# Token-row mixer kernel: another order of each engine's steps, by an urgency offset per step and chunk

### What is the reference?

```python
def layer0(x, mod):                      # layer 1 has the same frame
    h = _layernorm(x) * (1 + ca) + sa
    x = x + ga * mixer(h)                # L0: LRU scan + gelu MLP; L1: rmsnorm, scan, silu MLP
    h = _layernorm(x) * (1 + cb) + sb
    x = x + gb * experts(h)              # L1: attention over the 2 rows of a token, then experts
# L0 mixer
Bu = jnp.einsum('bld,nd->bln', x3d.astype(jnp.complex64), Bn)
states = _lru_scan(lam.astype(jnp.complex64), Bu)
y = jnp.einsum('bln,mn->blm', states, C_re + 1j * C_im).real + jnp.einsum('bld,md->blm', x3d, D_mat)
z = jax.nn.gelu(y @ W1) @ W2
out = x3d + jax.nn.sigmoid(res_logit) * z
# L0 experts: 8 experts of 128 -> 512 -> 128, top 2, and one shared expert
out = jax.nn.silu(xf @ Ws1 + bs1) @ Ws2 + bs2
for e in range(E):
    h = jax.nn.silu(xf @ We1[e] + be1[e]) @ We2[e] + be2[e]
    w = jnp.sum(tg * (ti == e), axis=-1)
    out = out + w[:, None] * h
# L1 mixer
_, h = jax.lax.associative_scan(combine, (A, normed), axis=1)
x1 = x + h * c_out + normed * d_skip
ff_out = jnp.einsum('bth,dh->btd', silu(jnp.einsum('btd,hd->bth', n2, ff_fc_w)), ff_proj_w)
# L1 experts: 8 experts of 128 -> 256 -> 128, top 2, with a capacity per expert
within = jnp.arange(N * K) - offsets[sorted_exp]
valid = within < cap
fc1 = jax.nn.gelu(jnp.einsum('ech,ehf->ecf', xt, moe_w1))
fc2 = jnp.einsum('ecf,efh->ech', fc1, moe_w2).reshape(T, H)
moe_out = jnp.zeros((N, H), hidden_states.dtype).at[padded_tid].add(fc2 * padded_probs[:, None])
```

### What was edited?

Some assumed durations in `TIMES` are altered, and the assumed delay between engines goes from 0.2 to 0.27 us. A table `URGENCY` gives each kind of step a number for each chunk (for the steps of the expert blocks, for each layer and group: 0 and 1 are the first layer, 2 and 3 the second). The number is subtracted from the key by which a ready step is picked, so a positive one brings a step forward and a negative one holds it back. The steps, their needs, their semaphores and what they compute stay as they are. Most rows of the table are left out here.

```diff
--- before.py
+++ after.py
@@ -343,18 +343,18 @@
 
         TIMES = {
             "PE": stages("a_tp:0.6 a_bu:1.9 a_y:1.9 a_hid0:1.9 a_hid1:1.9 a_z:4.6 ga_mm:0.5 b_tp:0.6 b_r1:0.9 b_lg:0.9 b_cn:1.3 b_tab:1.9 "
-                         "b_sel:0.3 b_gt:0.6 s_hid:0.87 s_out:4.6 m_tp:0.2 m_hid:0.92 m_out:0.92 m_hid1:0.47 m_out1:0.47 "
-                         "d_tp:1.0 d_tp2:0.6 d_tp3:0.6 d_fc:1.8 d_pj:1.8 d_bk:0.6 e_tp:0.6 e_qk:1.4 e_at:0.6 e_pj:0.9 e_tp2:0.6 "
+                         "b_sel:0.3 b_gt:0.6 s_hid:0.87 s_out:4.6 m_tp:0.25 m_hid:0.92 m_out:0.92 m_hid1:0.5 m_out1:0.5 "
+                         "d_tp:1.0 d_tp2:0.6 d_tp3:0.6 d_fc:1.8 d_pj:2.9 d_bk:0.6 e_tp:0.6 e_qk:1.4 e_at:0.6 e_pj:0.9 e_tp2:0.6 "
                          "e_lg:0.9 e_cn:1.3 e_tab:1.9 mod_turn:1.0 mod0_mm:1.4 mod_mm:2.6 mod_x:0.6"),
             "ACT": stages("res_gate:0.3 a_h:0.8 a_yc:0.7 a_gel0:1.3 a_gel1:1.3 b_h:0.8 b_rl:0.7 b_e:0.3 b_e2:0.3 b_gtc:0.7 "
-                          "s_act:0.7 m_xt:0.3 m_act:1.4 m_act1:0.5 c_w:1.5 f_w:1.5 "
+                          "s_act:0.7 m_xt:0.3 m_act:1.2 m_act1:0.42 c_w:1.5 f_w:1.5 "
                           "d_nf:0.7 d_nt:1.2 d_n2t:1.2 d_x1t:0.7 d_n2:0.7 "
-                          "d_g:1.3 e_l1:0.8 e_qv:1.0 e_e:0.4 e_aot:0.7 e_l2:0.8 e_e2:0.3 mod_tw:1.1 mod0_cp:1.1 mod_cp:2.0"),
-            "DVE": stages("a_ve:1.6 a_xn:1.4 a_u:2.0 ga_w:1.8 a_x:0.7 b_ve:1.6 b_xn:1.4 b_top:1.9 b_csp:0.4 b_rk:1.3 b_oh:2.4 b_tac:0.3 b_d:0.3 "
+                          "d_g:1.3 e_l1:0.8 e_qv:1.0 e_e:0.3 e_aot:0.7 e_l2:0.8 e_e2:0.3 mod_tw:1.1 mod0_cp:1.1 mod_cp:2.0"),
...
                           "b_t2:1.6 b_g:0.9 "
-                          "blk:3.0 blk_ix:0.2 blk_rest:4.0 s_x:1.4 m_y:0.3 c_x:2.8 "
-                          "d_ve:1.6 d_xn:1.4 d_ve2:1.8 d_x1:2.1 d_ve3:1.8 d_u:1.2 d_x:0.7 e_ve:1.6 e_xn:1.4 e_ve2:1.6 "
-                          "e_n1:1.4 e_dd:2.2 e_ao:2.2 e_h1:2.3 e_n2:1.4 e_top:2.1 e_csp:0.4 e_rk:1.6 e_oh:2.4 e_tac:0.3 e_w:0.6 f_o:3.5 "
+                          "blk:2.7 blk_ix:0.2 blk_rest:4.0 s_x:1.4 m_y:0.3 c_x:2.7 "
+                          "d_ve:1.6 d_xn:1.4 d_ve2:1.8 d_x1:2.75 d_ve3:1.8 d_u:1.2 d_x:0.7 e_ve:1.6 e_xn:1.4 e_ve2:1.6 "
+                          "e_n1:1.4 e_dd:2.2 e_ao:2.2 e_h1:2.3 e_n2:1.4 e_top:2.5 e_csp:0.4 e_rk:2.3 e_oh:3.0 e_tac:0.3 e_w:0.6 f_o:3.4 "
                           "upper:3.0 small:1.5 mod0_rows:1.2 mod_rows:2.0 mod_xc:0.5"),
             "POOL": stages("a_rs:1.1 a_ws:1.4 b_rs:1.1 b_mod:2.6 x_ga:1.26 g0:2.5 g1:2.5 d_rs:1.1 d_ht:2.6 d_rs2:1.1 "
                            "d_rs3:1.1 e_rs:1.1 e_mod:2.6 e_rs2:1.1 e_rs3:1.1"),
@@ -493,9 +493,161 @@
 
             if b[0] in BY_DMA and b[0] != name:
                 return 2.4
-            return 0.2 if engine_of[b[0]] != engine_of[name] else 0.03
+            return 0.27 if engine_of[b[0]] != engine_of[name] else 0.03
 
         TABLE_LOAD, RELUCTANCE = 1.28, 5.0
+
+        BLOCK_TASKS = "w_ld x_ga m_tp m_xt m_hid m_act m_out m_hid1 m_act1 m_out1 m_y".split()
+
+        URGENCY = {
...
+            "a_tp": {0: -38.6, 1: -150.3, 2: -78.9, 3: -381.7},
...
+            "a_z": {0: 44.8, 1: -60.1, 2: -46.6, 3: -230.0},
...
+            "b_oh": {0: 36.5, 1: 403.8, 2: 224.3, 3: 160.8},
...
+            "b_xn": {0: 12.2, 1: 251.2, 2: -78.4, 3: 31.3},
...
+            "d_x1": {0: 300.5, 1: 308.1, 2: -126.7, 3: -134.3},
...
+            "d_xn": {0: 317.6, 1: 431.9, 2: 89.8, 3: -11.1},
...
+            "e_dd": {0: -330.4, 1: 730.3, 2: 166.0, 3: 218.7},
...
+            "e_oh": {0: -601.9, 1: 516.6, 2: -60.4, 3: -9.0},
...
+            "e_top": {0: -520.0, 1: 480.7, 2: -129.2, 3: -19.7},
...
+            "e_xn": {0: -691.0, 1: 229.6, 2: -248.4, 3: -87.1},
+            "f_o": {0: 6.5, 1: -17.9, 2: -82.1, 3: -92.7},
...
+            "g0": {0: 93.9, 1: 42.4, 2: 28.5, 3: 113.1},
+            "g1": {0: 188.0, 1: 202.6, 2: 232.6, 3: 165.6},
...
+            "m_hid": {0: 237.6, 1: -244.4},
+            "m_hid1": {2: -42.6, 3: -83.7},
...
+            "m_tp": {0: 237.5, 1: -244.8, 2: -16.3, 3: -74.0},
...
+            "s_out": {0: 159.5, 1: 12.9, 2: 216.6, 3: -535.0},
+            "s_x": {0: -87.9, 1: -131.3, 2: -28.1, 3: -866.6},
...
+            "w_ld": {0: 21.8, 1: 26.8, 2: -94.4, 3: -100.3},
+            "x_ga": {0: -96.6, 1: 11.8, 2: -57.3, 3: -8.4},
...
+        }
+
+        def urgency(name, n):
+
+            if name in BLOCK_TASKS:
+                n = n // NB
+            elif name == "y_st":
+                n = n // PAIRS
+            elif name in ("g0", "g1", "s_hid", "s_act"):
+                n = n // TPC
+            return URGENCY.get(name, {}).get(n, 0.0)
 
         def listed():
 
@@ -532,7 +684,7 @@
                     def key(item):
                         name, n = item[1]
                         change = 0 if eng != "ACT" or table_of(name, n) in (None, table) else RELUCTANCE
-                        return change - tail[item[1]], n
+                        return change - tail[item[1]] - urgency(name, n), n
 
                     pick = min((item for item in waiting if item[0] <= now), key=key)
                     at = max(now, pick[0])
```

More of the change, by code:

```diff
@@ L351, in adaln_two_layers @@
                           "d_nf:0.7 d_nt:1.2 d_n2t:1.2 d_x1t:0.7 d_n2:0.7 "
-                          "d_g:1.3 e_l1:0.8 e_qv:1.0 e_e:0.4 e_aot:0.7 e_l2:0.8 e_e2:0.3 mod_tw:1.1 mod0_cp:1.1 mod_cp:2.0"),
-            "DVE": stages("a_ve:1.6 a_xn:1.4 a_u:2.0 ga_w:1.8 a_x:0.7 b_ve:1.6 b_xn:1.4 b_top:1.9 b_csp:0.4 b_rk:1.3 b_oh:2.4 b_tac:0.3 b_d:0.3 "
+                          "d_g:1.3 e_l1:0.8 e_qv:1.0 e_e:0.3 e_aot:0.7 e_l2:0.8 e_e2:0.3 mod_tw:1.1 mod0_cp:1.1 mod_cp:2.0"),
+            "DVE": stages("a_ve:1.6 a_xn:1.4 a_u:2.0 ga_w:1.8 a_x:0.7 b_ve:1.6 b_xn:1.4 b_top:2.2 b_csp:0.4 b_rk:1.5 b_oh:3.0 b_tac:0.3 b_d:0.3 "
@@ L495, in after @@
                 return 2.4
-            return 0.2 if engine_of[b[0]] != engine_of[name] else 0.03
+            return 0.27 if engine_of[b[0]] != engine_of[name] else 0.03
         TABLE_LOAD, RELUCTANCE = 1.28, 5.0
+        BLOCK_TASKS = "w_ld x_ga m_tp m_xt m_hid m_act m_out m_hid1 m_act1 m_out1 m_y".split()
+        URGENCY = {
+            "a_bu": {0: 84.3, 1: 25.5, 2: 165.4, 3: -261.0},
+            "a_gel0": {0: 68.4, 1: 85.5, 2: 25.8, 3: -225.8},
+            "a_gel1": {0: 107.3, 1: -40.6, 2: 117.6, 3: -171.0},
+            "a_h": {0: -39.7, 1: -152.2, 2: -75.0, 3: -337.1},
+            "a_hid0": {0: -72.7, 1: -35.2, 2: -67.2, 3: -242.1},
+            "a_hid1": {0: 334.2, 1: 257.4, 2: 267.9, 3: 62.6},
+            "a_rs": {1: 4.0, 2: 74.6, 3: -122.5},
+            "a_tp": {0: -38.6, 1: -150.3, 2: -78.9, 3: -381.7},
+            "a_u": {0: 23.8, 1: 17.6, 2: 34.0, 3: -245.9},
+            "a_ve": {1: 136.4, 2: 88.0, 3: -54.8},
+            "a_ws": {0: 5.5, 1: -54.3, 2: 24.9, 3: -281.2},
+            "a_x": {0: 13.2, 1: 61.5, 2: 89.5, 3: -271.0},
+            "a_xn": {1: 126.1, 2: 12.4, 3: -131.1},
+            "a_y": {0: 54.6, 1: -14.8, 2: 58.3, 3: -143.2},
+            "a_yc": {0: 104.5, 1: 37.2, 2: 22.6, 3: -230.5},
+            "a_z": {0: 44.8, 1: -60.1, 2: -46.6, 3: -230.0},
+            "b_cn": {0: 40.5, 1: 288.9, 2: 42.0, 3: 99.9},
+            "b_csp": {0: 85.7, 1: 367.0, 2: 86.4, 3: 120.9},
+            "b_d": {0: -57.1, 1: 268.6, 2: -40.2, 3: 25.0},
+            "b_e": {0: 3.2, 1: 382.2, 2: 5.7, 3: 39.2},
+            "b_e2": {0: 43.5, 1: 244.9, 2: 72.1, 3: 105.7},
+            "b_g": {0: 71.7, 1: 340.2, 2: 99.3, 3: 214.4},
+            "b_gt": {0: -40.5, 1: 319.5, 2: -34.4, 3: 109.8},
+            "b_gtc": {0: -6.7, 1: 402.9, 2: 68.2, 3: 9.7},
+            "b_h": {0: 129.5, 1: 504.1, 2: 150.2, 3: 152.3},
+            "b_lg": {0: 59.3, 1: 385.6, 2: 117.0, 3: 123.0},
+            "b_mod": {0: 23.6, 1: 342.6, 2: 110.5, 3: 142.2},
+            "b_oh": {0: 36.5, 1: 403.8, 2: 224.3, 3: 160.8},
+            "b_r1": {0: 71.4, 1: 433.0, 2: 87.5, 3: 118.0},
+            "b_rk": {0: -47.7, 1: 385.1, 2: 65.0, 3: 137.8},
+            "b_rl": {0: -46.8, 1: 333.6, 2: -68.8, 3: 71.8},
+            "b_rs": {0: 134.7, 1: 420.1, 2: 175.4, 3: 265.5},
+            "b_sel": {0: 69.4, 1: 375.7, 2: 127.3, 3: 148.5},
+            "b_t2": {0: 40.0, 1: 416.7, 2: 121.6, 3: 166.6},
+            "b_tab": {0: -37.4, 1: 308.7, 2: 28.3, 3: 5.5},
+            "b_tac": {0: 62.0, 1: 383.9, 2: 100.6, 3: 96.2},
+            "b_top": {0: 123.3, 1: 354.1, 2: 140.9, 3: 155.9},
+            "b_tp": {0: -14.4, 1: 216.7, 2: 10.1, 3: 87.9},
+            "b_ve": {0: -62.1, 1: 216.1, 2: -39.5, 3: 4.8},
+            "b_xn": {0: 12.2, 1: 251.2, 2: -78.4, 3: 31.3},
+            "blk": {0: 39.3, 1: 2.2, 2: 14.6, 3: -6.3},
+            "blk_ix": {0: 91.3, 1: 70.2, 2: 29.3, 3: 43.0},
+            "blk_rest": {0: -35.3, 1: 17.2, 2: -4.6, 3: -36.7},
+            "c_w": {0: 2.3, 1: -53.1, 2: 18.9, 3: -95.8},
+            "c_x": {0: 133.1, 1: -4.8, 2: -0.9, 3: 89.7},
+            "d_bk": {0: 305.6, 1: 286.3, 2: -33.6, 3: -99.7},
```

(88 more changed lines are left out.)

### What does the profiler show before the change?

One profiled execution on the slowest core, in us unless ns is written; L12 is line 12 of the kernel. 1 busy time (PEld: TensorE's weight loads), 2 busy tenths in 40 slices (PEclk: granted clock), 3 DMA queues, 4 the chain that ended last, 5 costly groups with the idle time before them and its releaser, 6 DMA issues.

```text
span 526.0 us, 7794 instructions
## 1 busy us (share of the span) xinstructions
PE 379.8 (72%) x2248; PEld 306.3 (58%) x2248; DVE 285.2 (54%) x1166; ACT 199.1 (38%) x520; POOL 228.8 (44%) x234
## 2 busy tenths in 40 slices
PE   2658989799999999857899757379877653786400
PEld 2425647567888976746778646257656543675300
DVE  5996583671228571237555567975576757211122
ACT  1023441318865542325756411058743001354100
POOL 2022310035255202787566277185870046654172
PEclk9979976999999999987999956559988665599755
DMA  4462412055467844252867122237652024377422
GB/s 122 126 219 88 135 43 65 34 183 155 125 197 218 234 134 128 79 176 91 252 186 190 60 58 54 60 89 162 176 127 75 5 71 141 98 216 207 123 54 60
DMA packets 54157, 66.00 MB, mean 125 GB/s; under 512 B 9143, under 2 KB 38308, under 8 KB 54116
## 3 DMA queue, kind: packets, MB, share of 16 engines
q1 hardware_dynamic: 49124, 55.28, 34.3%
q0 software_dynamic: 4992, 10.23, 9.1%
HBM read 56.32 MB, written 15.47 MB: 136 GB/s over the span
## 4 chain that ended last, share of the span: by engine, by line
PE 47%; DVE 21%; POOL 12%; DMA 8%; issue 7%; ACT 3%; SPq 1%; POOLq 0%; ACTq 0%; DVEq 0%
PE PS L961 42%; POOL YG L738 6%; DMA RF<-tokens,XIX 5%; PE PS L966 3%; POOL RF L738 3%; DVE PA L1554 2%; DVE ST L1285 2%; PE PS L1156 2%; POOL RS L688 2%; DVE XN L1304 1%; DMA outs<-RF 1%; DVE PB L1557 1%; POOL HT L723 1%; SPq L571 1%; DVE MV L1288 1%
## 5 line engine op out<-in xcount | busy, mean ns | idle before, releaser
L738 POOL DMA_INDIRECT RF<-tokens,XIX x92 | 92.0, 1000 | 118.4 <-PE PS L1156 62.8
L961 PE MATMUL PS<-RF,RE 128*128 128x128 f32 x552 | 87.1, 298 | 10.2 <-ACT RF L856 3.3
L738 POOL DMA_INDIRECT YG<-outs,YIX x64 | 63.2, 988 | 65.4 <-DMA outs<-RF 47.4
L961 PEld LDWEIGHTS PS<-RF,RE 128*128 128x128 f32 x552 | 76.0, 207 | 20.5 <-issue 8.6
L961 PE MATMUL PS<-RE 128*128 128x128 f32 x552 | 83.6, 290 | 4.7 <-DVE RF L1664 3.5
L961 PEld LDWEIGHTS PS<-RE 128*128 128x128 f32 x552 | 73.6, 201 | 11.6 <-issue 9.2
L1664 DVE COPY RF<-PS 128x128 f32<-128x128 f32 x92 | 26.6, 289 | 87.1 <-PE PS L961 84.9
L688 POOL TENSOR_TENSOR RS<-VE,MH 128x4 f32<-128x4 f32 x32 | 33.1, 1035 | 82.8 <-DVE VE L1296 81.4
L868 ACT ACTIVATE RE<-PS,B1B 128x128 f32<-128x128 f32 x184 | 52.4, 374 | 7.8 <-PE PS L961 7.7
L1156 PE MATMUL PS<-ID,RF 128*128 128x128 f32 x92 | 28.3, 307 | 23.0 <-DMA RF<-tokens,XIX 21.4
L961 PE MATMUL PS<-PB,PA 128*64 128x128 f32 x128 | 22.8, 353 | 22.4 <-DVE PB L1557 22.4
(11 more groups left out here) (271 smaller groups left out, 680.2 us busy)
## 6 DMA issues: line engine op xcount, KB each, us to landing
RE<-weights SPq DMA_DIRECT2D x46, 512.0 KB, 4.5
RE<-weights SPq DMA_DIRECT2D x46, 256.0 KB, 3.4
outs<-RF SPq DMA_DIRECT2D x44, 128.0 KB
weights<-in_L_ffn_We_dram SPq DMA_DIRECT2D x1, 2048.0 KB
weights<-in_L_ffn_We_dram SPq DMA_DIRECT2D x8, 256.0 KB
RF<-tokens,XIX POOLq DMA_INDIRECT x92, 3.5
X<-in_L_attn_x3d_dram SPq DMA_DIRECT2D x4, 256.0 KB, 3.2
weights<-in_L_ffn_moe_w_dram SPq DMA_DIRECT2D x1, 1024.0 KB
```

The source lines that it names most:

```text
L738: nc.gpsimd.indirect_dma_start(out=dst, out_offset=None, in_=src, in_offset=bass.IndirectOffsetOnAxis(ap=index, axis=0)).then_inc(sem, 16)
L961: return nc.tensor.matmul(PS[0:rows, bank, cols], lhsT, rhs, start=start, stop=stop)
```

### How fast was the old version?

| what | before |
|---|---|
| median of 3 runs | 528.24 us (525.51 to 535.36) |
| the profiled execution | 527.78 us, span 526.0 us |
| TensorE (PE) busy | 379.8 us, 72% |
| VectorE (DVE) busy | 285.2 us, 54% |
| GpSimd (POOL) busy | 228.8 us, 44% |
| ScalarE (ACT) busy | 199.1 us, 38% |
| mean granted TensorE clock | 0.839 |
| chain that ended last | PE 47%, DVE 21%, POOL 12%, DMA 8%, issue 7%, ACT 3% |

### What was predicted before the run?

TensorE was taken to lead the chain that ended last, busy 379.8 of 526.0 us. Filling 18 of 72 idle us, plus a few from the clock, less 2 for new waits: 528 - 20 = 508 us, range 486 to 530.

### Faster or slower?

The kernel now needs 4.3% less time.

The kernel after takes 505.75 us, the median of four runs (500.89 to 514.28); the kernel before, in the same rounds, 527.14 us. The ratio is 0.957, 95% interval 0.947 to 0.968; a run more than 1.5% above the fastest of its kernel counts as slow and is left out of the ratios, though not of the medians. The profiled execution after is the fastest of its four (500.89 us), so the two traces stand 26.8 us apart in span and the medians 21.4 us.

What follows compares the result with a forecast made beforehand.

Steps and rivals of the forecast that it cites:

- the front: Before 100 us, up to the first block gathers: little can move; no gain in the sum.
- the end: From the gather at 442.76 to 526.0 us: group 1's 23 expert blocks and 16 gathers can't move, nothing left to overlap.
- clock: On TensorE: a few us more from the better granted clock when it is denser.
- the same work in another order can win only idle time: On all engines: the same 7794 instructions reordered win only where an engine idles while other work could run.
- a quarter of the 72 idle us: On TensorE from 220 to 460 us: 18 us of the 72 us idle would be filled.
- the offsets make the gain: In the lists' order: new offsets reorder groups, mixers and chunk 0's second routing to fill TensorE's holes, 18 us.
- The feared way: Second layer: chunk 0's routing held back delays group 1's, group 0's blocks uncovered; 550 us; slower by over 2%: 0.13.
- Its price: Second layer, group 0's blocks without cover: half of one stretch of about 55 us, making 550 us.

Runs made afterwards that it cites:

- the one rule: Altered durations plus second-layer group 0 expert blocks brought forward by 100, no other offsets, timed against the kernel before: 515.43 us, 0.980 of it.

### Why was the prediction right about the time and wrong about where it comes from?

The forecast was 508 us, with 486 to 530; the kernel takes 505.75 us, 0.957 of the time before. The time and the direction were right; most steps of the sum were not. The worst of them were the front and the end, set at nothing, where the traces show 12.8 and 6.3 us.

**The cause.** Routing gets through sooner at the front, and at the meetings of the two groups one group's results are ready before the other group's gathers need GpSimd. Neither half of the change makes the gain alone: with the altered durations alone the kernel took 523.59 us (ratio 0.988), with the offsets alone 530.44 (1.004), with both 505.75 (0.957). With the durations alone the second layer's results came late, with the offsets alone the first layer's. Three parts make up the 26.8 us between the traces: 12.8, 5.0 and 9.0.

1. The front, 12.8 us up to the first row numbers (their copy starts a group's block gathers). TensorE had chunk 0's slot table (16 matmuls on the one-hots that VectorE builds) behind 40 matmuls of the shared expert, and VectorE stood idle for 10.48 us before it could build chunk 1's one-hots. Moving that one step in the kernel before gave 522.45 us (ratio 0.986) and row numbers 3.4 us earlier; putting it back in the kernel after brought the row numbers from 99.2 to 111.3 us and 512.17 us in all. A second step counts for more: with the pick of the row numbers also put ahead of chunk 1's shared expert (and one rule for the second layer, which leaves the front alone), they came at 101.9 us, 10.1 earlier than before, and the kernel took 521.79 us against 528.58 with that rule alone. Up to 4.2 of the 12.8 us may be TensorE's clock: those 40 matmuls took 10.3 us in the trace before and 6.1 in the one after.
2. The meeting in the first layer, 8.9 us between group 1's row numbers and group 0's in the second layer, less the 3.9 that the stretch ahead of it lost: 5.0. Group 0's blocks now end well ahead of group 1's row numbers, so GpSimd gathers most of their results while it has nothing else to do: the first result gather comes 15.8 us before the next group's row numbers instead of 1.6. Of the eleven kernels traced, the five with the altered durations have this lead at 15.6 to 19.5 us and the stretch at 124.4 to 125.6; the six without have -8.0 to 8.9 and 132.5 to 141.6. But the stretch alone flatters: together with the one ahead of it, it took 228.9 us before, 223.9 after, and 228.7 with the durations alone in spite of a lead of 19.5. No run moved this lead with nothing else, so this part is argued from that regularity and not shown.
3. The meeting in the second layer, 6.3 us behind the last row numbers and 2.7 in the routing ahead of them. The 16 result gathers take 20.5 us of GpSimd, 1.25 us each; in the kernel before, 4 of them stood between group 1's block gathers, which by that is 5.0 of the 6.3 us (an estimate). With a lead (from the first result gather to the next group's row numbers) of 25.6 us or more the last stretch takes 76.5 to 78.4 us in six traces, with 15.5 us 83.6 to 85.8 in three, with 5.5 or less 94.7 and 95.3. This lead was moved by runs: lowering the offsets of group 0's blocks in the kernel after made it 5.5 us, the stretch 95.3 and the kernel 517.39 us (beside 526.03 for the kernel before); bringing these blocks forward by one rule, with the altered durations alone, took the stretch from 94.7 to 76.5 us. The five runs of that kernel (507.06 to 517.24 us) all lie below the four with the durations alone (520.84 to 528.35), though the kernel before also took 4.3 us less beside them (526.03 and 530.30).

A lead that is too long seems to be paid for as well. With 36.8 to 43.8 us group 1's routing took 103.6 to 111.2 us instead of the 97.7 after, and the rule that does nothing but bring those blocks forward left the kernel before where it was (528.58 us, ratio 1.001). What the many offsets add to the durations is, by the traces, the short last stretch without the long routing: 97.7 + 78.4 = 176.1 us (174.6 with the one table put back) against 180.1 with the one rule and 193.5 with the durations alone. These are single executions, and which of the 488 numbers do it was not tried.

**Step by step.**

- That the same work in another order can win only idle time: half right. Idle time of TensorE fell by 15.1 us. But its busy time fell by 11.7 as well, for the same number of matmuls. The mean granted clock was 0.855 instead of 0.839, which on 379.8 us is 7.1 (an estimate); the sum had some 4 us for it.
- That a quarter of the 72 idle us between 220 and 460 us, 18 us, would be filled: mis-sized. Between the second and the fourth row numbers TensorE's idle time fell from 233.7 - 168.5 = 65.2 to 222.1 - 162.0 = 60.1 us, by 5.1, and the stretch by 11.6.
- That little can move before 100 us: wrong, the front was the largest part, 12.8 us. The busy tenths of TensorE looked nearly full there (7 to 9); the idle engine was VectorE, with 10.48 us in one piece, and the chain went through the matmuls that it waited for.
- That the end can't move, as nothing is left to overlap there: wrong by 6.3 us. The last blocks had nothing left to overlap, but their first gathers still queued behind the other group's results on GpSimd: the stretch from 442.76 us, read as group 1's alone, also holds four gathers of group 0 (444.02 to 450.12).
- That the offsets make the gain: wrong as far as they were to do it alone. The prediction passed over the altered durations, without which the offsets gave a ratio of 1.004.
- The feared way, that chunk 0's second routing is held back, did not come: its one-hots stood at 298.1 instead of 314.1 us. Its price, half of 55 us on top of 528, is 555 us and not the 550 that were written. A smaller price showed in another form, as the longer routing when blocks are put ahead of it by a single rule.

So the time came out near 508 by luck: parts left out of the sum (front, end) or taken too small (clock) stood in for the middle, which was taken too large.

### What carries over to other kernels?

In a program of fixed lists per engine, look for one long wait of any engine on the chain, not only for holes of the busiest one, and see which step on the releaser's list stands ahead of the one that is waited for. Where groups meet on an engine that handles both, ask when the one group's output is ready against the other's start: here a lead of 25.6 us, a little more than the 20.5 us that the gathers take, gave the short last stretch, 15.5 us did not, and with 36.8 us or more the routing took longer. When a search changes both the assumed durations and the priorities, time the four combinations, since neither may be worth much alone.

### What was not expected of the hardware?

The same lists ran up to the first row numbers in two kernels (the altered durations alone, and these with one rule for the second layer's blocks), and took 104.4 and 98.4 us in the traced executions. Here are the 20 us in which they part (busy time by engine, then clock, DMA share, GB/s), the one with the durations alone first, and then the first eight matmuls of the shared expert in each:

```profile
80.00:100.00 20.00, 20.00 (x93) 15.57 (x91) 11.29 (x45) 4.67 (x8) 0.00 (x0) 0.66 0.46 144
```

```profile
80.00:100.00 20.00, 19.94 (x123) 14.57 (x122) 16.18 (x59) 4.43 (x8) 1.12 (x1) 1.00 0.45 143
```

```profile
84.22 2.06 PE L1113 MATMUL PS<-WS,RF 128*128 128x128 f32 x8
```

```profile
84.11 1.16 PE L975 MATMUL PS<-WS,RF 128*128 128x128 f32 x8
```

TensorE was busy for 20.00 and 19.94 of the 20 us, and yet the granted clock was 0.66 in one and 1.00 in the other: the same eight matmuls took 2.06 us at the lower level (1.2 GHz) and 1.16 at the upper (2.4 GHz). In the kernel before, the 40 matmuls of chunk 0's shared expert took 10.3 us (82.97 to 93.24), after 6.1 (84.49 to 90.58); so up to 4.2 of the front's 12.8 us are the clock (8 of them took 2.07 us before and 1.16 after). Whether the order brings the fall is not shown: these matmuls ran at the lower level, in part or nearly all, in all four traces with chunk 0's table behind them, and in two of the seven with the table ahead (the altered durations alone, and the offsets alone). The three traces with the front of the kernel before still took 112.0, 112.7 and 115.7 us, and those with the front of the kernel after 99.2 and 99.0.
